# Build of the adjacency tiles: the heads of VectorE's four passage loops at fixed instruction slots

**Trace summary.** How to read it: one execution, slowest core, us unless ns; L and a number is a source line. 1 busy time by engine, 2 the same in 40 slices (tenths; PEclk the granted TensorE clock), 3 DMA queues, 4 the chain that set the end, 5 groups by cost and what they waited for, 6 DMA issues and landing times. The chain is left out here.

```text
span 4821.5 us, 91354 instructions
## 1 busy us (share of the span) xinstructions
PE 4098.8 (85%) x27769; PEld 3057.9 (63%) x27770; DVE 2513.3 (52%) x8274; ACT 1095.3 (23%) x2360; POOL 554.9 (12%) x641
## 2 busy tenths in 40 slices
PE   4968887888877779999999999599999507999997
PEld 3933333333333437888868888499999506888886
DVE  7999999999988863111131111455555531111111
ACT  1001222222223341000020000333333202333332
POOL 1000000000000000000000000123222362222221
PEclk7579999999999879999989999799999758999998
DMA  8000011111111123333323333233333422322223
GB/s 207 0 0 14 40 53 53 65 55 53 53 53 67 67 97 117 133 134 138 130 106 133 136 142 121 83 121 122 115 115 115 146 83 46 71 53 53 53 55 79
DMA packets 135288, 419.67 MB, mean 87 GB/s; under 512 B 24373, under 2 KB 82060, under 8 KB 128730
## 3 DMA queue, kind: packets, MB, share of 16 engines
q1 hardware_dynamic: 107658, 367.41, 21.7%
q0 software_dynamic: 26816, 51.08, 4.9%
q10 hardware_dynamic: 784, 0.79, 0.1%
HBM read 292.13 MB, written 133.51 MB: 88 GB/s over the span
## 5 line engine op out<-in xcount | busy, mean ns | idle before, releaser
L760 PE MATMUL bank<-xbuf,abuf 128*128 128x256 f16 (+1 forms) x7203 | 1622.0, 274 | 16.7 <-ACT xbuf L968 8.0
L762 PE MATMUL bank<-xbuf,abuf 128*128 128x256 f16 x7203 | 1617.3, 273 | 0.1
L1195 DVE TENSOR_SCALAR xbuf<-xbuf 128x392 f16<-128x392 f16 x3264 | 1089.7, 376 | 0.0
L719 PE MATMUL bank<-xbuf 128*128 128x392 f16 x3264 | 929.4, 358 | 156.4 <-DVE xbuf L1195 148.2
L760 PEld LDWEIGHTS bank<-xbuf,abuf 128*128 128x128 f16 x7203 | 700.7, 97 | 144.0 <-ACT xbuf L968 23.9
L719 PEld LDWEIGHTS bank<-xbuf 128*128 128x128 f16 x3264 | 313.7, 100 | 730.0 <-DVE xbuf L1195 649.5
L762 PEld LDWEIGHTS bank<-xbuf,abuf 128*128 128x128 f16 x7203 | 699.9, 97 | 104.3 <-issue 1.0
L929 ACT ACTIVATE abuf<-bank 128x392 f16<-128x392 f32 x784 | 326.4, 502 | 1042.1 <-PE bank L723 1042.1
L1192 DVE TENSOR_TENSOR xbuf<-xbuf 128x256 f16<-128x256 f16 x1632 | 464.6, 285 | 146.1 <-issue 116.7
L833 PE MATMUL bank<-abuf,xbuf 128*128 x1696 | 429.3, 381 | 11.3 <-issue 10.0
L840 PE MATMUL bank<-xbuf,abuf 128*128 128x256 f32 x1696 | 434.2, 384 | 0.0
(11 more groups left out here) (268 smaller groups left out, 3336.7 us busy)
## 6 DMA issues: line engine op xcount, KB each, us to landing
abuf<-adj SPq DMA_DIRECT2D x147, 800.0 KB, 5.9
abuf<-adj SPq DMA_DIRECT2D x147, 768.0 KB, 4.5
adj<-abuf SPq DMA_DIRECT2D x49, 1568.0 KB, 5.2
xbuf<-in_L_ffn_W_dram POOLq DMA_DIRECT2D x16, 1024.0 KB, 7.5
routed<-blank SPq DMA_DIRECT2D x1, 14706.0 KB, 56.2
abuf<-routed SPq DMA_DIRECT2D x54, 258.0 KB, 2.7
out_dram<-sums SPq DMA_DIRECT2D x1, 6250.0 KB, 23.0
nodes<-in_x_dram SPq DMA_DIRECT2D x1, 6144.0 KB
```

The source lines that it names most:

```text
L719: mm_ = pe.matmul(windows[u * PW + b][:, 0:HB], onehot_lo[:, u, :, k], onehot_w[:, u, k, b * HB:(b + 1) * HB], start=False, stop=False)
L760: return pe.matmul(acc[s][:, 0:wide_], a16[:, s, h, :], x_hi[:, h, 0:wide_], start=(h == 0), stop=(h == NT - 1))
L762: return pe.matmul(acc[s][:, 0:D], a16[:, s, h, :], x_lo[:, h, :], start=False, stop=False)
L1195: dve.tensor_scalar(onehot_w[:, u, k, :], iota_w, w_base[:, bass.ds(t * WPT + g * WB + u, 1)], key[:, bass.ds(q_ + k, 1)], ALU.add, ALU.is ...
```

**Starting point.**

| what | value |
|---|---|
| median of three runs | 4820.03 us |
| the profiled execution: its own time | 4823.1 us |
| its span | 4821.5 us |
| granted TensorE clock, mean | 0.916 of full speed |
| PE busy | 4098.8 us (85%) |
| DVE (VectorE) busy | 2513.3 us (52%) |
| ACT (ScalarE) busy | 1095.3 us (23%) |
| first and last one-hot operation of VectorE | 287.0 and 1793.2 us |
| VectorE busy in 1000 to 1200 us | 184.91 of 200 us |
| PE busy in the same stretch | 160.46 of 200 us |

**Computes.**

```python
xn = _layernorm(x, axis=-1)
x = x + gnn(xn, src, dst) + linear_attention(xn)     # both in the first two thirds of the kernel
x = x + mixture_of_experts(layernorm(x))             # two of eight experts for each node

# gnn: three rounds of
h = h * norm_src[:, None] @ W
agg = jax.ops.segment_sum(h[src], dst, num_segments=N)   # done as a product with an adjacency matrix
out = agg * norm_dst[:, None] + b
```

**Change tried.** The passage loop of VectorE gets a fixed place for its first instruction, in each of the four groups: the slot, counted within a block of 256 instructions of VectorE's program, is 0, 56, 128 or 184. The loader fills the space ahead with padding, and the program branches over it. No operation, wait or operand is changed; the instructions before and behind each loop move with it.

```diff
-                    with dve.Fori(lo, hi) as p:
+                    with nc.Fori(lo, hi, engines=[mybir.EngineType.DVE], head_slot={mybir.EngineType.DVE: (0, 56, 128, 184)[g]}) as p:
                         for u in range(WB):
                             q_ = nc.s_assert_within(dve.snap(p * CK + off[u]), 0, EPP - CK,
                                                     skip_runtime_bounds_check_because="a window's chunks, first to last")
```

**After the run.** New time over old: 1.0016, so close to no change.

| kernel | median us | runs | ratio to before (95% interval) |
|---|---|---|---|
| before | 4820.64 | 20 | |
| after | 4826.88 | 20 | 1.0016 (1.0009 to 1.0023) |

The change costs 6.2 us, 0.16%: little, but clear of the noise. The profiled execution of after took 4832.73 us, with a span of 4831.2 us and a mean granted clock of 0.917.

The account below looks back on a forecast made before the run. The prediction took VectorE to set the pace where the change acts; of about 45 us gained, some is lost in the last tiles, leaving 40 us: 4820 - 40 = 4780 us, range 4718 to 4835 us.

Parts of the forecast that it names:

- VectorE sets the pace of the build: In the build, VectorE issues window after window and TensorE, busy 160.46 of 200 us there, follows.
- The idle time ahead of groups 1 and 3 belongs to the place of the code, and not to the reading of the loop bounds: Ahead of VectorE's first windows: an instruction-fetch border between groups causes about 1.8 us idle a tile, 88 us over 49 tiles.
- The change adds nothing and can only move waits: At VectorE's passage loops: no operation is taken away, waits only move; at most 116.7 us at stake.
- One wait of two goes, one moves to a better hidden border, 45 us in all: With all four loops in one block, each tile gains about 1 us; other queued small operations partly hide the remaining wait.
- The way to the other side: outer loop and inner loops displace each other's code, 1 us more in a tile: Group 0's entry and the outer back branch wait longer: 4869 us over 49 tiles; slower by over 0.2% had chance 0.23.
- The later loops of VectorE matter little: VectorE's loops behind the build shift by an unknown amount, but VectorE is seldom the limit there.

**Why the prediction was wrong.**

The forecast was a gain of 40 us to 4780 us; the kernel became 6.2 us slower (4826.88 us). The main cause is the branch that the change adds at each entry of a passage loop: behind it the loop starts 184 to 278 ns later, and that is paid where VectorE was already standing idle for the entry. It shows in full ahead of group 3 of each tile, where the entry is 184 ns longer and the idle time grew from 38.6 to 47.7 us (48 x 184 ns is 8.8 us); ahead of group 1 the idle time grew by 2.2 us alone (76.4 to 78.6), and why not by more is open. With the slots on groups 1 and 3 alone the kernel was 15.1 us slower (1.0034, 1.0022 to 1.0046); with them on groups 0 and 2 alone there was no difference (0.9995, 0.9986 to 1.0004). The expected gain didn't come since what it was to remove has another cause.

- **VectorE sets the pace of the build.** Right: with the words of a group 32 bytes apart VectorE's idle time ahead of a window was 77.3 us less, and the build 71.9 us shorter (1505.7 to 1433.8 us).
- **The idle time ahead of groups 1 and 3 belongs to the place of the code, and not to the reading of the loop bounds.** This is the step that failed, and it is the other way round. The register load of a group's six words takes about 812 ns for groups 0 and 2 and about 1404 ns for group 3, by their address: with the words of a group 32 bytes apart instead of 24, and the code in its old place, group 3's loads took 809 ns and the kernel 4748.46 us, 67.9 us less. Group 1's load is longer still (2258 ns in the median) because it meets the store of the tile before: with that store issued later it took 1405 ns and the kernel 4764.87 us, 47.7 us less. The argument was that nearly the same instructions stand at every border, so only their place can differ; it left out that the same load reads other addresses, at another moment of the DMA's work. The load's row in the trace of the kernel before has a minimum, median and maximum of 809, 1246 and 3744 ns. And one instruction packet in 1100 us, while 40 tiles were stored, spoke against a fetch at each of these borders from the start.
- **The change adds nothing and can only move waits.** Wrong, and the step that gives the slowdown: 196 branches more, 604 against 408 in the loop's line, each with 184 to 278 ns more until the loop starts. The change as told, padding that the program branches over, says so; the branch was put at nothing without a reason.
- **One wait of two goes, one moves to a better hidden border, 45 us in all.** Nothing moved: the waits stayed at groups 1 and 3 (0.95 and 0.85 us before, 1.11 and 1.04 us after, in a tile each).
- **The way to the other side: outer loop and inner loops displace each other's code, 1 us more in a tile.** Not seen. Instruction packets were 18 and 12 before, 18 and 14 after, over a span with 196 loop entries. The Trainium skill's page "Runtime: NRT & Kernel Launch", section "Instruction fetch mechanics", says that a taken branch to a target outside the instructions held forces a fetch before execution goes on; these counts show no such fetch for each entry or tile of this kernel.
- **What place does change** is small: from the start of group 0's loop-closing branch to the start of the loop's next instruction it took 316 ns before and 197 ns after (medians). No idle time fell with it: ahead of group 0 it was 4.3 us before and 4.6 us after. The added branch lengthens an entry by 184 to 278 ns, by its place. The Trainium skill's "Advanced Engine Details and Errata", section "Control Flow Timing", has about 51 ns for a branch that is always taken and about 108 ns for a compare-and-branch. The profile calls the added one COMPARE_BRANCH, with a record of 47 ns; neither figure holds the time until the loop's first instruction, 181 to 275 ns behind the branch's start here.
- **The later loops of VectorE matter little.** Right: the span behind the build was 3028.4 us after and 3028.8 us before.

**What to carry to other kernels.**

When an engine stands idle at some loop entries and not at others, read the durations of the sequencer's own instructions there, the register loads first, before blaming the position of the code: the same instruction can differ by the address it reads and by the DMA in flight. An added branch showed where the engine was already waiting for its queue, and was mostly hidden where the queue was ahead; what hides it is not a property of the branch: once the register loads were short (words 32 bytes apart), the same slots cost 22.2 us instead of 6.2 us.

**What the runs showed of the hardware.**

- A register load of six words from the on-chip buffer took about 812 ns for every second group and about 1404 ns for the others when the groups stood 24 bytes apart, and, in tiles 1 to 48, about 809 ns for all but those that met a store when they stood 32 bytes apart. Which boundary counts was not tried.
- The same load, issued while a 1568 KB store from the on-chip buffer was in flight, took 1657 to 3744 ns in 43 of 43 cases at one border; with the store later the longest at that border was 1655 ns.
- A taken branch over padding has a record of 47 ns, but with it the loop's first instruction came 184 to 278 ns later than without, by its place. A loop-closing branch took 190 to 353 ns to the next instruction, by its place; what fills that time is not shown.
